# Unread products of 128 columns in TensorE's order, at the ends of two attentions and in three stages between

## The chip, the cores and the metric

The kernel runs on one core of a Trainium2 chip. The core has five engines with instruction streams of their own: TensorE (PE in the rows; its weight loads are PEld), VectorE (DVE), ScalarE (ACT), GpSimd (POOL) and SyncE (SP, which here only issues DMAs). The metric is the device time of one execution in microseconds (us). The granted clock is the share of its full speed that TensorE was given: 1.0 is 2.4 GHz, 0.5 is 1.2 GHz.

## What is computed

Four layers, each an attention over a context of 77 rows and a feed-forward part, all on a residual x of 2 x 1024 rows of 256 values, float32:

```
x = x + tanh(g_xattn[l]) * attention_l(layernorm(x), ctx)
x = x + tanh(g_ffn[l])   * ffn_l(layernorm(x))
```

| layer | attention | feed-forward |
|---|---|---|
| 0 | 16 heads, mask, biases | 16 experts that choose their 128 rows each (top-k over rows), and a shared one |
| 1 | one head, sigmoid in place of softmax | one-bit weights, quantised rows, a 3-tap convolution, silu |
| 2 | one head, softmax, aligned with the raw context | ternary weights, gelu |
| 3 | 16 heads | 8 experts, top 2 per row |

The change adds no term to this: its products are written to a bank of the matmul accumulator (PSUM) and never read.

## The kernel before

The rows of x stay on chip as 16 tiles of 128 rows. A stage works on groups of four tiles (512 rows). Every engine runs a list of instructions that is written out by hand; the only ties between engines are semaphores (wait_ge waits until one has reached a count, then_inc raises it). TensorE turns rows (a transpose through the identity K.ident into PSUM), ScalarE or VectorE copies the turned rows to SBUF, and products follow. PSUM is K.ps, eight banks of 512 float32 per partition.

Five places matter here, in the order of the program:

- multihead, at the end of its TensorE list (L590 to L593): turn_heads(NT - 1) turns the last tile's head outputs, project(NT - 1) multiplies by Wo, and tensor_end of GateAhead (L1714 to L1746) computes the router's logits, the last ones by last_logits(7) (L1729, 16 columns a product in layer 0, 8 in layer 3). It runs twice, in layer 0 and layer 3. Behind it in layer 0 come the shared expert's products (L2421, L2432), the turns of the expert scores (L2457) and on VectorE the rounds of top-8 (L2819 to L2823). In layer 3 the top-2 routing follows on VectorE, from the logits on.
- expert_choice_ffn, in the last part of its TensorE list (L2542 to L2662): the sigmoid attention (nxt: scores L1906, values L1917, row turns L1889), which overlaps the one-bit stage (bit: row turns L2096, up products L2128). GpSimd scales the quantised rows (L2084), ScalarE copies them turned (L2102), VectorE takes the rest (L2109), and ScalarE centres the products (L2137).
- align_and_ternary (L1001): row turns turn_a and turn_x (both L1061), scores (L938), turns of the exponentials turn_p (L1094), values (L1105), ternary up products (L1132) and down products (L1165). ScalarE copies turned rows at L1251, makes exponentials at L1256 and normalised rows at L307 and L1267; VectorE adds the values to x at L1419.
- the same function's end, after down(3, 3).
- the start of the second 16-head attention: keys L517, row turns L403, values of the context L450, queries L411.

Functions that begin with their own nc.Block end with a change of block, in which all engines meet.

A float32 product of 128 rows by 128 columns of weights appears in the trace as two records, and so do its weight loads; a turn appears as one. The order of instructions that is shown further below lists a product once.

## Time and profile before

| | |
|---|---|
| median of three timed runs | 1057.44 us (1051.9, 1057.44, 1059.24) |
| the profiled execution's own time | 1049.91 us |
| its span, first to last instruction | 1048.2 us |
| TensorE busy | 964.9 us, 92% of the span |
| VectorE, ScalarE, GpSimd busy | 603.3, 489.6, 288.2 us |
| mean granted clock of TensorE | 0.972 |

The profiled execution is one run of the same kernel and faster than the three. The views used are the windows (busy time of each engine in a stretch, with the granted clock), and the timeline (instructions in order, equal neighbours merged, with the idle time before each and the instruction that ended it). Times in them are microseconds from the span's start. A busy share near 1 at half clock says only that the engine had work, not that it was at its peak.

### The profile page before, as it was taken

To read this page: it belongs to the slowest core of one execution; us is meant where nothing else is said; L and a number is where in the kernel's file an instruction comes from. 1 tells how busy PE (TensorE), PEld (TensorE's weight loads), DVE (VectorE), ACT (ScalarE), POOL (GpSimd) and SP (SyncE) were. 2 spreads that over 40 slices of the span, in tenths; PEclk is the share of its full clock that TensorE was granted. 3 is DMA by queue.
4 is the path that set the end of the run, shared out by engine and by line. 5 is a ranking of instruction groups with operands and counts; after the bars stand their busy time and mean duration, and the time that the engine had idled before them with its cause. 6 is when DMAs were issued, how large, how long until landed. Compare 5 with 4: busy or idle time off the path is not lost. (4 is left out here: it accounts for less than half of the span.)

```text
span 1048.2 us, 17878 instructions
## 1 busy us (share of the span) xinstructions
PE 964.9 (92%) x6340; PEld 829.7 (79%) x6341; DVE 603.3 (58%) x1253; ACT 489.6 (47%) x744; POOL 288.2 (27%) x271
## 2 busy tenths in 40 slices
PE   6999989989999999867888899899998899999997
PEld 5778868878888888645777678877785799999996
DVE  5858759951223222789897899676685622222221
ACT  3654522121111111688785778355452456656661
POOL 2000000032444352280016011700000244444442
PEclk9999989999999999989997899999999999999999
DMA  9100040025657664011000010260114333223332
GB/s 300 62 1 22 21 142 21 21 67 166 189 171 212 188 166 91 15 41 40 1 1 1 1 41 2 83 245 21 41 42 149 98 51 50 43 47 50 50 44 32
DMA packets 62498, 79.35 MB, mean 76 GB/s; under 512 B 7340, under 2 KB 46855, under 8 KB 62439
## 3 DMA queue, kind: packets, MB, share of 16 engines
q1 hardware_dynamic: 48807, 59.95, 17.0%
q0 software_dynamic: 13632, 18.62, 10.3%
q8 instruction: 36, 0.59, 0.2%
q14 instruction: 23, 0.19, 0.1%
HBM read 60.73 MB, written 17.83 MB: 75 GB/s over the span
## 5 line engine op out<-in xcount | busy, mean ns | idle before, releaser
L3139 PEld LDWEIGHTS ps<-room,xn_sb 128*128 128x128 f32 x1248 | 145.6, 192 | 2.7 <-issue 0.8
L3139 PE MATMUL ps<-room,xn_sb 128*128 128x128 f32 x1248 | 146.3, 275 | 0.6 <-issue 0.6
L282 POOL TENSOR_TENSOR norm_vec<-norm_vec,powers 128x4 f32<-128x4 f32 (+2 forms) x27 | 29.0, 1073 | 360.4 <-DVE norm_vec L276 360.4
L3092 POOL DMA_INDIRECT out_x<-f_yo,f_give x39 | 62.0, 1589 | 109.7 <-DVE f_yo L3337 97.4
L3208 ACT ACTIVATE xn_sb<-w_L_ffn_w 128x1024 f32 x78 | 82.2, 1057 | 20.8 <-DVE f_te L3305 10.8
L3331 DVE TENSOR_TENSOR room<-room,ps 128x512 f32<-128x512 f32 x39 | 26.8, 688 | 109.5 <-PE ps L3139 109.5
L2831 DVE TENSOR_TENSOR room<-room,ps 128x1024 f32<-128x1024 f32 x24 | 29.3, 1219 | 104.3 <-issue 55.4
L2441 PE MATMUL ps<-b_room,room 128*128 128x256 f32 x384 | 85.6, 380 | 3.7 <-DVE room L2831 1.6
L2441 PEld LDWEIGHTS ps<-b_room,room 128*128 128x128 f32 x384 | 72.6, 190 | 14.1 <-issue 1.8
L2647 ACT ACTIVATE room<-ps 128x1024 f32<-128x1024 f32 x24 | 24.6, 1024 | 117.3 <-PE ps L2421 117.3
L2398 POOL DMA_INDIRECT acc_rows<-f_eo,f_idx x32 | 52.4, 1638 | 94.6 <-DVE f_eo L2857 49.6
L3147 PE MATMUL ps<-w_L_ffn_w,room 128*128 x312 | 73.9, 380 | 0.9 <-DVE room L3331 0.9
L492 PE MATMUL ps<-a_vblk,a_pT 128*128 128x51 f32 (+1 forms) x640 | 74.7, 272 | 0.0
L492 PEld LDWEIGHTS ps<-a_vblk,a_pT 128*128 128x128 f32 (+1 forms) x640 | 74.0, 192 | 0.2 <-issue 0.2
L736 DVE TENSOR_REDUCE a_mx<-ps 128x16 f32<-128x1232 f32 x32 | 46.0, 1437 | 28.8 <-PE ps L462 15.0
L2421 PE MATMUL ps<-f_x_room,b_room 128*128 128x256 f32 x256 | 58.7, 382 | 3.6 <-ACT f_x_room L2677 3.6
L3147 PEld LDWEIGHTS ps<-w_L_ffn_w,room 128*128 128x128 f32 x312 | 56.2, 190 | 7.1 <-issue 1.1
L3213 ACT ACTIVATE room<-ps 128x512 f32<-128x512 f32 x39 | 23.3, 597 | 77.9 <-PE ps L3139 77.0
L2432 PE MATMUL ps<-f_x_room,b_room 128*128 128x256 f32 x256 | 57.9, 379 | 0.0
L2421 PEld LDWEIGHTS ps<-f_x_room,b_room 128*128 128x128 f32 x256 | 48.0, 190 | 11.7 <-issue 3.8
L2432 PEld LDWEIGHTS ps<-f_x_room,b_room 128*128 128x128 f32 x256 | 48.6, 190 | 6.6
L481 PE MATMUL ps<-ident,a_pr 128*128 128x128 f32 x320 | 47.1, 278 | 7.1 <-ACT a_pT L684 2.5
(402 smaller groups left out, 2052.5 us busy)
## 6 DMA issues: line engine op xcount, KB each, us to landing
w_L_ffn_w<-in_L_ffn_w SPq DMA_DIRECT2D x24, 512.0 KB, 8.7
b_room<-in_L_ffn_Wg SPq DMA_DIRECT2D x16, 512.0 KB, 4.5
b_room<-in_L_ffn_Wu SPq DMA_DIRECT2D x16, 512.0 KB, 5.8
b_room<-in_L_ffn_Wd SPq DMA_DIRECT2D x16, 512.0 KB, 5.5
xn_rows<-xn_sb SPq DMA_DIRECT2D x8, 512.0 KB, 2.9
x_sb<-in_x SPq DMA_DIRECT2D x4, 512.0 KB, 6.4
xn_sb<-in_L_ffn_w SPq DMA_DIRECT2D x2, 1024.0 KB, 7.6
x_sb<-acc_rows SPq DMA_DIRECT2D x4, 512.0 KB, 5.6
```

Of the source, the lines that this page charges most:

```text
L481: m = pe.transpose(ps[0:w, 4 + r % 2, (part - lo) * P:(part - lo + 1) * P], pr[:, n % 2, part * P:part * P + w], K.ident[:, :])
L492: m = pe.matmul(ps[:, 6, h * HV:(h + 3) * HV], pT[0:w, n % 2, part, :], vblk[0:w, n // TB, part, :, :].rearrange("p j c -> p (j c)"), star ...
L736: dve.tensor_reduce(mxt, sc, AX.X, ALU.max).then_inc(sh_step, 1)
L2398: pool.indirect_dma_start(acc_dram[:, :], bass.IndirectOffsetOnAxis(ap=idx[:, n:n + 1], axis=0), eo[e % 2][:, b, :], None, compute_op=ALU. ...
L2421: m = pe.matmul(ps[:, f // 2, (f % 2) * W:(f % 2 + 1) * W], g[:, k, f * P:(f + 1) * P], rhs[k], start=(k == 0), stop=(k == KT - 1))
L2432: m = pe.matmul(ps[:, 2 + f // 2, (f % 2) * W:(f % 2 + 1) * W], u[:, k, f * P:(f + 1) * P], rhs[k], start=(k == 0), stop=(k == KT - 1))
L2441: m = pe.matmul(ps[:, 4 + p, j * D:(j + 1) * D], hT[p][:, f, j * P:(j + 1) * P], w[:, f, :], start=(f == 0), stop=(f == FT - 1))
L2831: dve.tensor_tensor(hT[p][:, :, :].rearrange("p a c -> p (a c)"), ge[p][:, :], ps[:, 2:4, :].rearrange("p a c -> p (a c)"), ALU.mult).then ...
L3092: pool.indirect_dma_start(out_rows[:, :], bass.IndirectOffsetOnAxis(ap=give[:, j:j + 1], axis=0), yo[j % 2][:, :], None, compute_op=ALU.ad ...
L3139: m = pe.matmul(ps[:, banks[p], f * P:(f + 1) * P], wb[p][:, n, i, f * P:(f + 1) * P], xsT[p][:, i * P:(i + 1) * P], start=(i == 0), stop= ...
L3147: m = pe.matmul(ps[:, Y_BANK, 0:D], hid[p][:, f * P:(f + 1) * P], w2[:, e, f, :], start=(f == 0), stop=(f == FT - 1))
L3208: act.activation(wb[p][:, n, :, :], w[:, e, :, :], ACT.Copy).then_inc(w_sb, 1)
```

## The change

A helper unread issues n products of the identity with itself, 128 columns each, into a bank that nothing reads at that point. It is called at these places of TensorE's list:

| place | products |
|---|---|
| each 16-head attention: before the last head turn, before the last projection, before the last router logits | 2, 1, 3 |
| sigmoid attention and one-bit stage: before the last scores, before row turns 2 and 3, before the first up product | 10, 2, 5, 9 |
| align block: before turn_p(0), before values(0), before scores(1), before turn_x(0), before turn_x(2), at the end | 5, 1, 7, 6, 7, 4 |

That is 68 products. Where the bank could still be read by another engine, a semaphore wait stands before them: the wait for two sigmoids is moved ahead of the ten, a wait for the third sigmoid stands ahead of the two, one for the first maxima ahead of the six, and one each for the fourth and the thirty-first gelu ahead of the seven and the four. No other engine's list changes.

```diff
--- before.py
+++ after.py
@@ -60,6 +60,12 @@
     _used[name] = _used.get(name, 0) + 1
     name = f"{name}_{_used[name]}"
     return ctx.enter_context(nc.sbuf_tensor(name, shape, dt))
+
+
+def unread(pe, K, bank, n):
+
+    for _ in range(n):
+        pe.matmul(K.ps[:, bank, 0:P], K.ident[:, :], K.ident[:, :], start=True, stop=True)
 
 
 def semaphores(nc, ctx, prefix, names):
@@ -587,7 +593,9 @@
                         ahead.tensor(pe, n, s_used)
                     if n:
                         project(n - 1)
+                unread(pe, K, 5, 2)
                 turn_heads(NT - 1)
+                unread(pe, K, 5, 1)
                 project(NT - 1)
                 if ahead is not None:
                     ahead.tensor_end(pe)
@@ -1167,13 +1175,18 @@
                     m.then_inc(y_ps, 1)
 
                 turn_a(2)
+                unread(pe, K, 2, 5)
                 turn_p(0)
                 turn_a(3)
+                unread(pe, K, 2, 1)
                 values(0)
+                unread(pe, K, 2, 7)
                 scores(1)
                 turn_a(4)
                 turn_a(5)
                 scores(2)
+                pe.wait_ge(a_used, 1)
+                unread(pe, K, 0, 6)
                 turn_x(0)
                 turn_p(1)
                 turn_x(1)
@@ -1188,6 +1201,9 @@
                 scores(3)
                 turn_p(2)
                 up(0, 5)
+                pe.wait_ge(h_sb, 4)
+                pe.wait_ge(h_hi, rounded_by_act(4))
+                unread(pe, K, 0, 7)
                 turn_x(2)
                 values(2)
                 turn_x(3)
@@ -1243,6 +1259,9 @@
                 down(3, 1)
                 down(3, 2)
                 down(3, 3)
+                pe.wait_ge(h_sb, 31)
+                pe.wait_ge(h_hi, rounded_by_act(31))
+                unread(pe, K, 0, 4)
 
             @block.scalar
             def _(act):
@@ -1743,6 +1762,7 @@
             pe.transpose(ps[:, self.LOGITS, i * P:i * P + 96], self.lgT[:, i * P:(i + 1) * P], K.ident[0:96, 0:96])
         last_logits(6)
         last_rows(7)
+        unread(pe, K, 5, 3)
         last_logits(7).then_inc(self.l_ps, 1)
 
     def scalar(self, act, n):
@@ -2557,13 +2577,19 @@
                 nxt.values(pe, 5, (nxt.s_x, 4))
                 nxt.turn_rows(pe, 6, (nxt.turned, 5))
                 nxt.turn_rows(pe, 7, (nxt.turned, 6))
-                nxt.scores(pe, 3, (nxt.s_z, 2))
+                pe.wait_ge(nxt.s_z, 2)
+                unread(pe, K, 1, 10)
+                nxt.scores(pe, 3)
                 bit.turn_rows(pe, 0, (x_done, 1))
                 nxt.values(pe, 6, (nxt.s_x, 5))
                 nxt.values(pe, 7, (nxt.s_x, 6))
                 bit.turn_rows(pe, 1, (x_done, 2))
+                pe.wait_ge(nxt.s_z, 3)
+                unread(pe, K, 0, 2)
                 bit.turn_rows(pe, 2, (nxt.turned, 7))
+                unread(pe, K, 0, 5)
                 bit.turn_rows(pe, 3, (nxt.turned, 8))
+                unread(pe, K, 0, 9)
                 bit.up(pe, 0, (nxt.s_z, 4))
                 bit.up(pe, 1, (nxt.s_x, 8))
                 bit.turn_rows(pe, 4)
```

TensorE's order at the start of the align block (ident is the identity, keys_a the folded keys, f_sm the exponentials, f_pT the same turned), before:

```order
L1061 MATMUL ps<-ident,xn_sb 128x128 x4
L1094 MATMUL ps<-ident,f_sm 77x128 x4
L1061 MATMUL ps<-ident,xn_sb 128x128 x4
L1105 MATMUL ps<-ctx_nat,f_pT 128x256 x4
L938 MATMUL ps<-keys_a,xnT_sb 128x77 x8
L1061 MATMUL ps<-ident,xn_sb 128x128 x8
L938 MATMUL ps<-keys_a,xnT_sb 128x77 x8
L1061 MATMUL ps<-ident,xn_sb 128x128 x4
L1094 MATMUL ps<-ident,f_sm 77x128 x4
```

and with the change:

```order
L1069 MATMUL ps<-ident,xn_sb 128x128 x4
L68 MATMUL ps<-ident 128x128 x5
L1102 MATMUL ps<-ident,f_sm 77x128 x4
L1069 MATMUL ps<-ident,xn_sb 128x128 x4
L68 MATMUL ps<-ident 128x128
L1113 MATMUL ps<-ctx_nat,f_pT 128x256 x4
L68 MATMUL ps<-ident 128x128 x7
L946 MATMUL ps<-keys_a,xnT_sb 128x77 x8
L1069 MATMUL ps<-ident,xn_sb 128x128 x8
L946 MATMUL ps<-keys_a,xnT_sb 128x77 x8
L68 MATMUL ps<-ident 128x128 x6
L1069 MATMUL ps<-ident,xn_sb 128x128 x4
```

Four runs of products (L68) stand between the first turns and values, and a fifth before the row turn that follows the third scores. Nothing changed places.

TensorE's order at the end of the sigmoid attention (a_zT and g_lgT are sigmoids, room the quantised rows, f_xh and f_xl the two parts of the turned rows), before:

```order
L1889 MATMUL ps<-ident,xn_sb 128x128 x8
L1906 MATMUL ps<-xnT_sb,a_a 77x512 x2
L2096 MATMUL ps<-ident,room 128x128 x4
L1917 MATMUL ps<-a_v,g_lgT 128x256 x4
L2096 MATMUL ps<-ident,room 128x128 x12
L2128 MATMUL ps<-f_xh_1,f_q_1 128x512
L2128 MATMUL ps<-f_xl_1,f_q_1 128x512
```

and with the change:

```order
L1909 MATMUL ps<-ident,xn_sb 128x128 x8
L68 MATMUL ps<-ident 128x128 x10
L1926 MATMUL ps<-xnT_sb,a_a 77x512 x2
L2116 MATMUL ps<-ident,room 128x128 x4
L1937 MATMUL ps<-a_v,g_lgT 128x256 x4
L2116 MATMUL ps<-ident,room 128x128 x4
L68 MATMUL ps<-ident 128x128 x2
L2116 MATMUL ps<-ident,room 128x128 x4
L68 MATMUL ps<-ident 128x128 x5
L2116 MATMUL ps<-ident,room 128x128 x4
L68 MATMUL ps<-ident 128x128 x9
L2148 MATMUL ps<-f_xh_1,f_q_1 128x512
```

The ten stand before the last scores (L1906 before, L1926 now); the twelve turns are now three groups of four, with two, five and nine products behind them or between.

The last rows of the first attention, before:

```order
L510 MATMUL ps<-w_L_xattn_Wo,a_oT 128x256 x2
L502 MATMUL ps<-ident,a_on 128x128 x2
L510 MATMUL ps<-w_L_xattn_Wo,a_oT 128x256 x2
L1737 MATMUL ps<-xnT_sb,w_L_ffn_gate_w 32x512 x6
L1721 MATMUL ps<-ident,xn_sb 128x128 x4
L1743 MATMUL ps<-ident,g_lgT 128x96 x4
L1729 MATMUL ps<-w_L_ffn_gate_w,xnT_sb 128x16 x4
L1721 MATMUL ps<-ident,xn_sb 128x128 x4
```

and with the change:

```order
L516 MATMUL ps<-w_L_xattn_Wo,a_oT 128x256 x2
L68 MATMUL ps<-ident 128x128 x2
L508 MATMUL ps<-ident,a_on 128x128 x2
L68 MATMUL ps<-ident 128x128
L516 MATMUL ps<-w_L_xattn_Wo,a_oT 128x256 x2
L1756 MATMUL ps<-xnT_sb,w_L_ffn_gate_w 32x512 x6
L1740 MATMUL ps<-ident,xn_sb 128x128 x4
L1762 MATMUL ps<-ident,g_lgT 128x96 x4
L1748 MATMUL ps<-w_L_ffn_gate_w,xnT_sb 128x16 x4
L1740 MATMUL ps<-ident,xn_sb 128x128 x4
L68 MATMUL ps<-ident 128x128 x3
L1748 MATMUL ps<-w_L_ffn_gate_w,xnT_sb 128x16 x4
```

Two products stand before the last head turn (a_on), one before the last projection, three before the last logits of 16 columns.

## Rows read from the trace of the kernel before

**Rows 1.** The core's span and mean granted clock of TensorE.

```profile
core 0: 1048.2 us, clock 0.972
```

**Rows 2.** Half clock: length; busy PE, PEld, DVE, ACT, POOL; clock, DMA, GB/s.

```profile
145.50:152.30 6.80, 6.06 (x19) 4.55 (x19) 2.42 (x6) 1.70 (x2) 0.67 (x5) 0.50 0.80 251
...
459.50:466.30 6.80, 5.51 (x13) 4.37 (x14) 5.07 (x10) 5.09 (x11) 4.95 (x5) 0.50 0.21 77
...
565.30:582.40 17.10, 15.77 (x63) 13.91 (x64) 11.25 (x43) 7.85 (x17) 8.35 (x6) 0.50 0.00 1
599.50:606.30 6.80, 6.80 (x20) 5.08 (x18) 6.70 (x16) 6.39 (x11) 0.00 (x0) 0.50 0.00 1
674.60:678.00 3.40, 3.40 (x14) 2.70 (x13) 1.38 (x9) 1.68 (x4) 1.24 (x1) 0.50 0.83 291
...
sum 57.90, PE 54.38 PEld 40.61 DVE 39.56 ACT 30.79 POOL 19.84; mean PE 5.44 PEld 4.06 DVE 3.96 ACT 3.08 POOL 1.98
```

**Rows 3.** The same columns, stretches ahead of two of those falls.

```profile
142.00:145.50 3.50, 2.79 (x22) 2.35 (x20) 0.82 (x2) 0.66 (x2) 0.00 (x0) 1.00 0.43 146
...
561.90:565.30 3.40, 0.67 (x5) 0.42 (x4) 1.34 (x3) 1.44 (x2) 0.00 (x0) 1.00 0.01 2
```

**Rows 4.** Timeline (start, length; idle before, releaser), from the first attention's end.

```profile
144.53 1.06 PE L1729 MATMUL ps<-w_L_ffn_gate_w,xnT_sb 128*128 128x16 f32 x8 [0.69 <-ACT xnT_sb L1762]
...
146.34 3.75 PE L2421 MATMUL ps<-xnT_sb,b_room 128*128 128x256 f32 x8 [0.74 <-ACTq L2649]
...
148.43 0.43 DVE L2807 TENSOR_TENSOR f_sc<-f_lg,f_vec 128x256 f32<-128x256 f32 x1
...
149.88 1.91 PE L2457 MATMUL ps<-ident,f_sc 128*32 128x128 f32 x8
...
151.83 1.22 DVE L2819 MAX8 f_tw<-ps 32x8 f32<-32x1024 f32 x1 [2.98 <-PE ps L2457]
...
153.69 3.62 PE L2432 MATMUL ps<-xnT_sb,b_room 128*128 128x256 f32 x16
```

**Rows 5.** Windows again, from the first shared products to the last top-8 step.

```profile
160.00:216.00 56.00, 53.84 (x257) 45.60 (x256) 54.81 (x73) 11.90 (x18) 5.06 (x4) 1.00 0.06 19
```

**Rows 6.** Timeline, sigmoid attention's end and the one-bit stage's start.

```profile
448.37 2.83 PE L1906 MATMUL ps<-xnT_sb,a_a 128*77 128x512 f32 x4 [2.69 <-ACT xnT_sb L1896]
...
457.84 0.63 PE L2096 MATMUL ps<-ident,room 128*128 128x128 f32 x4 [1.63 <-POOL room L2084]
...
460.79 0.76 PE L2128 MATMUL ps<-f_xh,f_q 128*128 128x512 f32 x1 [2.33 <-DVE f_xl L2109]
...
467.17 1.19 ACT L2137 ACTIVATE f_va<-ps,w_L_ffn_conv_b,f_cws 128x1024 f32<-128x1024 f32 x1
```

**Rows 7.** Timeline, align block's start.

```profile
565.94 1.14 PE L1094 MATMUL ps<-ident,f_sm 128*77 128x128 f32 x4 [1.42 <-ACT f_sm L1256]
...
567.76 3.78 PE L1105 MATMUL ps<-ctx_nat,f_pT 77*128 77x256 f32 x8
...
570.89 0.57 ACT L1251 ACTIVATE xnT_sb<-ps 128x512 f32<-128x512 f32 x1
...
577.60 3.69 PE L938 MATMUL ps<-keys_a,xnT_sb 128*128 128x77 f32 x16 [0.69 <-ACT xnT_sb L1251]
577.80 2.06 ACT L1267 ACTIVATE xn_sb<-x_sb,f_spread 128x256 f32<-128x256 f32 x4
...
581.09 1.06 PE L1061 MATMUL ps<-ident,xn_sb 128*128 128x128 f32 x4
```

**Rows 8.** Timeline, align block, later group.

```profile
592.17 2.01 PE L938 MATMUL ps<-keys_a,xnT_sb 128*128 128x77 f32 x16 [0.73 <-ACT xnT_sb L1251]
...
598.63 0.66 PE L1061 MATMUL ps<-ident,xn_sb 128*128 128x128 f32 x4 [2.20 <-ACT xn_sb L1267]
```

**Rows 9.** Timeline, second attention's start.

```profile
673.35 1.29 PE L517 MATMUL ps<-ctxT,room 128*128 128x154 f32 x8 [2.37 <-PEq L1049]
```

**Rows 10.** Timeline, sixteen records of 128 columns at full clock.

```profile
827.77 1.95 PE L3139 MATMUL ps<-room,xn_sb 128*128 128x128 f32 x16
```

## The prediction

> **What bounds the kernel now.** I read the cores' row first, then the busy times by window, then the timeline around each place that the diff names. The mean granted clock is 0.972 over 1048.2 us [rows 1], so about 0.028 x 1048.2 x 2 = 59 us ran at 1.2 GHz, half clock. The windows find 57.9 us of it in ten stretches, of which TensorE was busy 54.4 us [rows 2]. If all that work lay on the path, full clock would give back 27 us; the question for each stretch is who waited for TensorE there. The longest is 565.3 to 582.4, 15.77 us busy of 17.1 [rows 2], at the start of the align block. Ahead of the falls the engine idled or ran short operations: it was busy 0.67 us of 3.4 before the one at 565.3, and before the one at 145.5 it was busy 2.79 of 3.5, but mostly with router products of 16 columns [rows 3, 4]. Elsewhere the kernel is bound by full-clock TensorE or by VectorE: from 160 to 216 VectorE is busy 54.81 of 56 us [rows 5].
>
> **Price of one unread product.** The trace shows no such product. The nearest row is a chain of 16 records of 128 columns at full clock, 1.95 us, 0.12 us each [rows 10]. A product of f32 operands that is no transpose has two records (the order lists 2 products for L510 where the trace has 4 records), so one costs 0.24 us at 2.4 GHz. The same 16 products of 77 columns take 3.69 us at half clock and 2.01 at full [rows 7, 8], so at 1.2 GHz I take twice: 0.48 us. All of them write a bank that nothing reads, so nobody waits for a result. Only what is queued behind them on TensorE can be late.
>
> **Do they fit in the waits?** Ten before the last sigmoid scores: 2.4 us in 2.69 idle [rows 6]. Five before the fourth turn of the one-bit stage: 1.2 in 1.63; nine before its first product: 2.2 in 2.33 [rows 6]. Two before the third turn: 0.5 us, with a gap that is not shown, so 0 to 0.5 late; the turn feeds ScalarE, whose slack is below, so nothing. Five in the align block before the turn of the exponentials: 1.2 in 1.42 [rows 7]. Seven before its later row turn: 1.7 in 2.20 [rows 8]. Four at its end lie in the block change, 1.0 in 2.37 [rows 9]. Three before the last router logits: 0.72 in 0.69 [rows 4]. At full clock these delay nothing measurable. The 2 and 1 around the last head turn are shorter still. The added semaphore waits ask for sigmoids, maxima and gelus that precede on ScalarE or VectorE what TensorE waits for next anyway; I cost them at nothing. If one were late, it would hold the row turn behind it.
>
> **First attention's end, -1.8 us.** The clock is at 1.2 GHz from 145.5 to 152.3 [rows 2]. Eight records of 256 columns take 3.75 us there, while 16 take 3.62 at full clock [rows 4]. The eight turns of the expert scores (L2457) start at 149.88 although the scores were ready at 148.43 + 0.43 = 148.86, and take 1.91 us; VectorE's first MAX8 starts at 151.83 behind them [rows 4]. At full clock the eight records would end by about 148.1, the turns start at 148.95 and take about half, so MAX8 starts at 150.0. VectorE has almost no idle time after that until the last round of top-8 [rows 5], so the 1.8 us reach the first routed expert. TensorE itself gains about 3 us, but it then waits for VectorE: bounds 0 (the clock falls anyway) and -3.
>
> **Sigmoid and one-bit, -0.5 us.** L1906 would take 0.9 us less than its 2.83 at half clock. Behind it VectorE and ScalarE are serial with GpSimd's row products (L2084), whose release the third turn awaits at 457.84 [rows 6], so I take half. The second stretch, 459.5 to 466.3 [rows 2], holds the first one-bit products from 460.79; but ScalarE reaches their result only at 467.17 [rows 6], several us after it is ready. So its end is worth nothing. Bounds 0 and -1.5.
>
> **Align block, -2.4 us.** Here TensorE is on the path. The first values (L1105, 3.78 us [rows 7]) would end 1.8 us earlier, but the scores behind wait for ScalarE's copy at 570.89 + 0.57 = 571.46, which follows rows of ScalarE's own; so this saving is a wait, the one that the seven products fill (1.7 of about 1.9 us). The scores at 571.5 save 3.69 - 2.01 = 1.7 us, the eight turns behind them some 0.6 net of copies; so the scores of 577.60 start at 575.3 and end at 577.3, where the row turn starts now at 581.09 [rows 7]: 3.8 us. But six unread products stand before that turn, and its rows (ScalarE from 577.80 on [rows 7], some 1.5 us earlier then) are ready at about 577.3, so the six, 1.4 us, are on the path: 3.8 - 1.4 = 2.4. This is the one place where I expect the change to pay for its products at full clock. Bounds: -3.8 if the six are hidden, +7.3 if the clock stays at half (below).
>
> **Later in it, -0.3; second attention's start, -1.7.** From 599.5 to 606.3 TensorE is busy throughout, but VectorE 6.70 of 6.80 and ScalarE 6.39 are too [rows 2]. I keep 0.3 (bounds 0 and -2). From 674.6 to 678.0 TensorE is busy 3.40 of 3.40, and VectorE only 1.38 [rows 2]: turns, values and the queries behind them are serial, so half of it, 1.7 us, comes off the start of the attention. Bounds 0 and -1.7. For the second attention's end I take nothing: the routing behind it is VectorE's; bound one more such stretch, -1.7.
>
> **Sum.** 1.8 + 0.5 + 2.4 + 0.3 + 1.7 = 6.7 us. The profiled execution took 1049.91 us, 1.7 more than its span, so 1043.2 for one like it. It is faster than all three timed runs (1051.9, 1057.44, 1059.24); the median of the four is 1054.7, 4.8 above it. Runs differ in where the clock falls, and I can't tell which of them the next will be like. With the 4.8 I predict **1048 us**, 0.9% under the median of 1057.44 and 0.6% under that of the four.
>
> **Rivals.** (1) *The clock follows gaps alone.* Then filling waits of 0.5 to 2.7 us changes nothing. Against it: the clock fell at 145.5, when the wait just before was 0.69 us [rows 3, 4]. The time would be that of before, about 1055. The Trainium skill (TensorE: Matmul & The Clock Gate, "Why this matters for your kernels") asks only that no idle gap between bursts exceed about 3 us. By that rule no place named here needs filling and the sum would be 0 instead of 6.7; the trace disagrees, with falls after gaps under 3 us throughout. Chance 0.14. (2) *The products pay at half clock.* If the block change before the align block (the fall at 565.3 comes 0.67 us of work into 3.4 [rows 3]) still drops the clock and it stays at 1.2 GHz, then the five cost 2.4 - 1.42 = 1.0, the seven 3.4 and the six 2.9 us, all on the path: +7.3. With two more at the nine products (4.3 in 2.33 idle) it is slower by 7 to 10 us, about 1063. It decides from the point at which the clock is still half when the seven start, near 569.5. For it: that stretch stayed low for 17 us under nearly continuous work. Against it: that work was of 77 columns or 77 rows, and the five and seven are full products. Chance 0.10. (3) *More than I count.* VectorE's or ScalarE's chains start earlier too, and the slower runs of before lost more to the clock than the profiled one: 11 to 16 us less, about 1042. Chance 0.18.
>
> **How the numbers follow.** My forecast, most of these falls gone and 3 to 10 us less, has 0.58. About 1% (10.5 us) is what a measurement of this kernel can tell from no change. The forecast lies within it in 9 of 10 cases, and 1 in 10 beyond; rival 1 is within; rival 2 beyond it in half or more of its cases; rival 3 beyond it nearly always. Faster by over 1%: 0.06 + 0.18 = 0.24. Slower by over 1%: 0.06. Same: 0.70. The range is 1041 to 1057: the low end takes most of rival 3, the high end rival 1, and the upper part of rival 2 is left out.
>
> **What would show it.** Right: clock 1.00 from 565 on, L938 near 2.0 us both times, the row turn at about 578.5 of today's count; MAX8 about 1.8 us sooner after the router; clock 1.00 around the first products of the second attention; mean clock 0.985 or more. The six unread products ending later than the rows of ScalarE confirm their 1.4 us. Wrong: half clock in the align block with L68 records at twice the spacing, a mean clock still near 0.972, or a wait on VectorE that takes each gain back.

## The result, and the profile after

The changed kernel took 1046.3 us (median of 10 runs), the kernel before beside it 1051.37 us (10 runs). The recorded ratio is 0.9964 with a 95% interval of [0.9947, 0.9981], that is 3.8 us less (2.0 to 5.6): within 1%. It is not the quotient of the two medians, which lie 5.1 us apart (0.9952). Where this text says how many us a kernel is below or above before, it goes by the recorded ratio, and it says so where the medians tell something else. Measured a second time (e11), beside e9, e10 and e12, the change came to 0.9952 [0.9936, 0.9968], 5.0 us less. The forecast was 1048, within 1%.

The profiled execution of the change took 1044.96 us against the 1049.91 of before, and its clock is higher. The cores' row, which answers to [rows 1]:

```profile
core 0: 1043.2 us, clock 0.987
```

The windows of the change, laid over the stretches that ran at half clock in [rows 2] (the columns are those of [rows 2]: length; busy time of PE, PEld, DVE, ACT, POOL; clock; DMA share and GB/s):

```profile
145.50:153.00 7.50, 6.16 (x33) 5.09 (x33) 4.90 (x10) 2.72 (x3) 0.67 (x5) 1.00 0.81 263
432.00:440.00 8.00, 7.18 (x20) 3.57 (x19) 4.14 (x16) 3.47 (x8) 1.01 (x1) 0.79 0.00 0
...
459.00:467.00 8.00, 7.63 (x42) 5.94 (x40) 5.75 (x11) 6.29 (x13) 6.54 (x6) 1.00 0.18 66
469.00:477.00 8.00, 6.25 (x18) 5.09 (x19) 7.68 (x8) 6.80 (x8) 0.50 (x1) 0.57 0.00 0
565.00:583.00 18.00, 15.62 (x111) 14.05 (x111) 15.45 (x52) 11.10 (x22) 8.34 (x6) 1.00 0.00 0
599.00:607.00 8.00, 4.90 (x15) 3.56 (x14) 7.72 (x24) 7.16 (x14) 1.80 (x1) 0.79 0.16 49
674.00:678.00 4.00, 3.16 (x28) 2.42 (x27) 1.46 (x2) 1.13 (x3) 3.23 (x9) 1.00 1.02 380
...
691.70:695.10 3.40, 3.40 (x26) 3.09 (x27) 2.60 (x4) 1.80 (x3) 0.00 (x0) 0.50 0.39 145
```

Where products were added the clock is 1.00: at 145, at 459, in all of the align block's start from 565 to 583, at 674. But it fell in three places where the kernel before ran at full speed: within 432 to 440, in the sigmoid stage ahead of that stage's first added product, within 469 to 477, behind the first one-bit products, and from 691.7 to 695.1, in the second attention, where before fell at 708.7 instead. The align block's second half clock, within 599 to 607, has become shorter.

The align block's start on TensorE, the rows that answer to [rows 7] (start, length; in brackets the idle time before and who ended it; L68 is the unread product, L1113 the values, L946 the scores, L1069 the row turns):

```profile
563.35 0.63 PE L1069 MATMUL ps<-ident,xn_sb 128*128 128x128 f32 x4 [2.00 <-PEq L106]
563.81 1.28 PE L68 MATMUL ps<-ident 128*128 128x128 f32 x10
565.39 0.66 PE L1102 MATMUL ps<-ident,f_sm 128*77 128x128 f32 x4 [0.30 <-ACT f_sm L1275]
...
566.74 1.99 PE L1113 MATMUL ps<-ctx_nat,f_pT 77*128 77x256 f32 x8
568.57 1.73 PE L68 MATMUL ps<-ident 128*128 128x128 f32 x14
570.97 2.01 PE L946 MATMUL ps<-keys_a,xnT_sb 128*128 128x77 f32 x16 [0.67 <-ACT xnT_sb L1270]
...
574.59 2.01 PE L946 MATMUL ps<-keys_a,xnT_sb 128*128 128x77 f32 x16 [0.74 <-ACT xnT_sb L1270]
576.43 1.55 PE L68 MATMUL ps<-ident 128*128 128x128 f32 x12
577.82 0.60 PE L1069 MATMUL ps<-ident,xn_sb 128*128 128x128 f32 x4
```

The block's first turn and its first scores before:

```profile
563.89 0.63 PE L1061 MATMUL ps<-ident,xn_sb 128*128 128x128 f32 x4 [1.96 <-PEq L100]
...
571.51 3.70 PE L938 MATMUL ps<-keys_a,xnT_sb 128*128 128x77 f32 x16
```

(Three groups of products, five, one and seven, stand before the first of these scores, and a fourth, the six, before the row turn; the count of four and a fifth given with the order is wrong.) The scores take 2.01 us both times (3.70 and 3.69 before), seven unread products take 1.73 us in fourteen records, 0.12 us a record as in [rows 10], and the row turn starts 14.5 us after the block's first turn (577.82 - 563.35) where it took 17.2 (581.09 - 563.89). VectorE's first MAX8 of the experts starts at the predicted time; the row that answers to [rows 4]:

```profile
150.01 1.22 DVE L2845 MAX8 f_tw<-ps 32x8 f32<-32x1024 f32 x1 [1.14 <-PE ps L2477]
```

And the half clock at 469 stands behind a wait that TensorE made for itself by being early (one-bit stage; L2148 is the up product, L2116 a turn of quantised rows):

```profile
466.25 0.39 PE L2148 MATMUL ps<-f_xl,f_q 128*128 128x512 f32 x1
470.75 1.11 PE L2116 MATMUL ps<-ident,room 128*128 128x128 f32 x4 [4.12 <-DVE f_xl L2129]
```

**One trace is not enough here.** To find where time went I cut every trace at the same six VectorE instructions and compared the lengths between them. The instructions are, by their starts in the kernel before: the cast of the experts' last indices at 219.74, a residual sum of the sigmoid attention at 441.16, the first quantiser maximum of the one-bit down part at 503.59, the low part of the align block's own rows at 582.83, the first softmax maximum of the second 16-head attention at 682.35 and the routing's count at 809.73. Below, in us (the last column is the rest of the span):

| kernel | to 219.7 | to 441.2 | to 503.6 | to 582.8 | to 682.4 | to 809.7 | rest |
|---|---|---|---|---|---|---|---|
| before | 219.7 | 221.4 | 62.4 | 79.2 | 99.5 | 127.4 | 238.5 |
| the change | 217.6 | 223.1 | 62.3 | 76.0 | 97.6 | 127.4 | 239.1 |
| the change again (e11) | 218.7 | 223.1 | 62.3 | 76.1 | 97.7 | 126.2 | 238.9 |
| ends only (e1) | 218.7 | 223.1 | 62.4 | 79.2 | 97.8 | 126.1 | 238.9 |
| sigmoid, one-bit only (e2) | 219.3 | 221.4 | 62.4 | 79.3 | 99.6 | 127.4 | 239.0 |
| align only (e3) | 217.9 | 224.6 | 61.1 | 75.8 | 97.7 | 126.7 | 241.2 |
| 8 columns (e5) | 218.9 | 223.1 | 62.4 | 82.3 | 100.2 | 127.4 | 238.9 |
| without the six (e4) | 217.6 | 223.1 | 62.4 | 75.1 | 97.9 | 127.9 | 240.2 |
| more fills (e6) | 219.4 | 221.4 | 62.0 | 76.0 | 97.6 | 127.2 | 239.7 |
| more fills, no six (e7) | 218.4 | 221.4 | 60.6 | 74.9 | 97.9 | 129.9 | 239.3 |
| align with fills (e8) | 221.2 | 224.7 | 63.5 | 76.0 | 97.7 | 127.2 | 239.9 |
| three fills, no six (e9) | 217.6 | 221.4 | 62.2 | 75.3 | 97.7 | 126.7 | 239.5 |
| three fills (e10) | 219.3 | 221.4 | 62.0 | 76.0 | 97.7 | 126.1 | 238.8 |
| three fills, no ends (e12) | 219.4 | 221.4 | 62.0 | 75.5 | 97.6 | 126.1 | 239.1 |

The kernels of a column whose code is the same up to there show what chance does. The column to 582.8 splits cleanly by what the kernel has in it; the first one doesn't.

Two other columns split by a fall of the clock that no product of any of these kernels is aimed at. The column to 503.6 holds a fall that starts near 497 in twelve of the fourteen traces (493.8 in e9, 503.4 in e8), behind a wait of 2.21 us. Only e3 and e7 are without it, and they are the short ones: e7 has 60.6 us where e6, e10 and e12, with the same code up to there, have 62.0. The column to 809.7 holds a fall between 688 and 717 in before, the change, e2, e4, e5 and e7; from the first softmax maximum to the second step behind it (720.07 in before) these six take 37.7 to 37.8 us and the other eight 36.5. So each of these falls costs 1.3 or 1.4 us. By before's windows TensorE was busy throughout in both and VectorE was not:

```profile
497.10:500.50 3.40, 3.40 (x9) 2.63 (x8) 2.46 (x2) 1.68 (x2) 0.00 (x0) 0.50 0.00 0
708.70:712.10 3.40, 3.40 (x21) 2.57 (x23) 1.41 (x4) 2.48 (x4) 0.00 (x0) 0.50 0.00 0
```

The first of them in e7, from the same instruction on:

```profile
495.26:498.66 3.40, 3.40 (x18) 2.82 (x17) 3.28 (x3) 2.71 (x3) 0.00 (x0) 1.00 0.00 0
```

No run fills either place.

### The profile page after: what moved, and what is told of

Read it like the earlier page. It is cut to its first block and busy times, and to the rows that moved or that the text cites. A ratio compares the mean times of both kernels' runs of the same rounds, so it can differ in the third digit from the quotient of the medians.

```text
span 1043.2 us, 18151 instructions
## 1 busy us (share of the span) xinstructions
PE 964.7 (92%) x6476; PEld 835.3 (80%) x6477; DVE 603.3 (58%) x1253; ACT 489.0 (47%) x744; POOL 287.8 (28%) x271
```

## The experiments

e1, e2, e3 and e5 ran on one chip beside one set of runs of before (median 1049.4 us), e4, e6, e7, e8 beside another (1050.15), e9 to e12 beside a third (1049.63). Diffs are against the change unless another kernel is named, and only their main lines are shown.

**e1, only the ends of the two attentions:** the sigmoid, one-bit and align products are out.

```diff
-                pe.wait_ge(nxt.s_z, 2)
-                unread(pe, K, 1, 10)
-                nxt.scores(pe, 3)
+                nxt.scores(pe, 3, (nxt.s_z, 2))
...
-                unread(pe, K, 2, 5)
                 turn_p(0)
...
```

> Only the unread products at the two attentions' ends (two, one and three). Theory A, each stage's gain is its own and is kept as far as the next stage whose clock falls on its own account: the first MAX8 of the experts starts at 150.0 us (151.83 before), nothing is gained at the second end, and the stretch at 432 us at half clock that the whole change showed comes here too and takes some 1.7 of the 1.8 back before 441 us; so the time is 0 to 2 us below that of the kernel before. Theory B, that the stretch at 432 us has its cause in the products behind it: it does not come, and 1.8 us or more reach the end.

Measured: 1049.52 us, ratio 0.9994 [0.9974, 1.0014]: 0.6 us less, between 2.7 less and 1.5 more (its median is 0.1 above that of before). The products did not hold the clock in this execution: the eight shared products behind the block change took 3.55 us and the MAX8 started at 151.10, not at the 150.0 that theory A has.

```profile
143.97 0.83 PE L68 MATMUL ps<-ident 128*128 128x128 f32 x6
144.82 1.07 PE L1737 MATMUL ps<-w_L_ffn_gate_w,xnT_sb 128*128 128x16 f32 x8
146.63 3.55 PE L2430 MATMUL ps<-xnT_sb,b_room 128*128 128x256 f32 x8 [0.74 <-ACTq L2658]
```

The fall at 432 came here too, without a product near it, and took 1.7 us (223.1 where before has 221.4): in this, theory A, since no product stands behind the place. But that the fall is chance alone is not shown. Of the nine traces without the six products that e6 puts ahead of it, the two without the fall reached the first cut at 219.3 and 219.7 us, and of the seven with it six came there earlier (217.6 to 218.9; e8 at 221.2). So the fall may come because the program arrives earlier, and it then takes back what the first attention's end gained. No run settles it.

**e2, only the sigmoid and one-bit products:**

```diff
-                unread(pe, K, 5, 2)
                 turn_heads(NT - 1)
-                unread(pe, K, 5, 1)
...
-                unread(pe, K, 2, 5)
                 turn_p(0)
...
```

> Only the 26 unread products in the sigmoid and one-bit stages. Theory A: the clock stays at full speed from 449 to 466 us, TensorE gets through the up products early, waits over 4 us in front of the turns at 470 us for VectorE's low part, the clock falls there for about 6.8 us, and the stage ends 0 to 1 us earlier; the time is 0 to 1 us below that of before. Theory B, the half clock of 459 to 466 us is a real cost: 1.5 us or more reach the end.

Measured: 1050.83 us, 1.0005 [0.9986, 1.0025], no gain (the medians are 1.4 us apart, the wrong way). The stage is 62.4 us long with them and without. As in the change, the clock is 1.00 from 459 to 467 and falls within 469 to 477:

```profile
459.00:467.00 8.00, 7.65 (x42) 5.93 (x40) 5.75 (x11) 6.29 (x13) 6.54 (x6) 1.00 0.20 66
469.00:477.00 8.00, 6.25 (x19) 5.13 (x20) 7.68 (x8) 6.80 (x8) 0.51 (x1) 0.57 0.00 0
```

VectorE is busy 7.68 us of the 8 in the second of these windows: it sets the pace there, and a faster TensorE only waits earlier. Theory A, though the time is not below that of before.

**e3, only the align products:**

```diff
-                unread(pe, K, 5, 2)
                 turn_heads(NT - 1)
-                unread(pe, K, 5, 1)
...
-                unread(pe, K, 1, 10)
...
```

> Only the 30 unread products of the align stage, with their waits. Theory A, the align stage carries most of the change: 2.5 to 3.5 us by the row turn near 577 us, about 1.7 more at the start of the second attention, of which later waits take up to 1 back; the time is 3.5 to 4.5 us below that of before. Theory B, the gains depend on those of the stages ahead: under 2 us.

Measured: 1045.43 us, 0.9954 [0.9931, 0.9976], 4.8 us less (4.0 by the medians), with an interval of 2.5 to 7.2: all that the whole change gains, as far as that can be told. The align stage is 3.4 us shorter (75.8 for 79.2), the next stretch 1.8 (97.7 for 99.5). The parts e1, e2, e3 add up to -0.6 + 0.5 - 4.8 = -4.9 us, the whole measured -3.8 and -5.0. Each part is known to 2 us or so, and by the medians they add up to -2.4, so the sum is no test of its own. Theory A.

**e5, the same products with 8 columns in place of 128:**

```diff
-        pe.matmul(K.ps[:, bank, 0:P], K.ident[:, :], K.ident[:, :], start=True, stop=True)
+        pe.matmul(K.ps[:, bank, 0:8], K.ident[:, :], K.ident[:, 0:8], start=True, stop=True)
```

> The whole change at the same places and in the same numbers, but each unread product moves 8 columns in place of 128. If a TensorE that is not idle is all that holds the clock, and a product's record is set by its weight load, the clock stays where it stayed with 128 columns and the time is that of the change, about 4 us below before. If it is the work in them, the clock falls again at 145, 449 to 466, 565 to 582, 600 and 675 us as before, its mean is near 0.972, and the time is within 1.5 us of the kernel before, or above it by what the products cost.

Measured: 1056.1 us, 1.0058 [1.0035, 1.008]: 6.1 us *more* than before, and some 10 more than the change. The align start, by windows and on TensorE:

```profile
565.00:583.00 18.00, 16.91 (x86) 15.85 (x85) 11.39 (x43) 8.35 (x17) 8.34 (x6) 0.62 0.01 1
```

```profile
565.23 1.18 PE L68 MATMUL ps<-ident 128*128 128x8 f32 x10
...
568.88 3.76 PE L1113 MATMUL ps<-ctx_nat,f_pT 77*128 77x256 f32 x8
572.43 2.99 PE L68 MATMUL ps<-ident 128*128 128x8 f32 x14
575.28 3.67 PE L946 MATMUL ps<-keys_a,xnT_sb 128*128 128x77 f32 x16
...
583.04 2.10 PE L68 MATMUL ps<-ident 128*128 128x8 f32 x12
```

Ten narrow records take 1.18 us where ten wide ones take 1.28, so TensorE's gaps are filled just as well: it is busy 16.91 of 18 us, more than the 15.62 of the change, and no idle time before an instruction there is over 0.7 us. Yet the clock is 0.62. So closing the gaps is not enough; the work in the products counts. Luck of one execution is a poor rival here: e11, with the wide products and falls at nearly the same points ahead (146.6 and 433.3; e5 146.7 and 433.4), has clock 1.00 in the same place,

```profile
566.00:584.00 18.00, 15.63 (x111) 13.99 (x111) 15.46 (x53) 11.10 (x21) 8.34 (x6) 1.00 0.00 0
```

and none of the ten traces with wide products in the align block is at half clock between 568 and 583, as before, e1, e2 and e5 are for most of it. With the clock at half, the fourteen records took 2.99 us, and the scores behind them started at 575.28 with no wait, as they had followed the values directly before [rows 7]: the products were on the path at the half-clock price. This is the mechanism of the forecast's rival 2, and rival 1 is out. Its size is another matter: of the 6.1 us only 3.1 lie in the align block (82.3 for 79.2), where rival 2 had 7.3, since the clock was back at 580.2 for the second scores (2.01 us), and 1.7 are the fall at 432. The Trainium skill's rule (TensorE: Matmul & The Clock Gate, "Why this matters for your kernels"), no idle gap over about 3 us, doesn't cover this stretch: the trace shows half clock with far shorter gaps. The two falls that the change itself left behind long waits (4.12 us before 470.75, above, and 3.10 before the second block of up products) agree with it. But the same wait in e5, 3.13 us, was followed by no fall:

```profile
612.74 0.50 PE L1140 MATMUL ps<-f_xh,tu 128*128 128x512 f32 x1 [3.13 <-DVE f_xl L1487]
```

```profile
613.00:620.00 7.00, 6.59 (x31) 5.18 (x31) 6.72 (x18) 6.79 (x14) 1.80 (x1) 1.00 0.50 147
```

**e4, the change without the six products before the row turn:**

```diff
                 scores(2)
-                pe.wait_ge(a_used, 1)
-                unread(pe, K, 0, 6)
                 turn_x(0)
```

> The change without the six unread products, and their wait, in front of the first turn of the align stage's own rows. Theory A: they stand on the path and cost 1.2 to 1.4 us (twelve records from 576.43 to 577.98 us in the trace of the change), and the clock does not need them: the row turn starts near 576.5 us in place of 577.82, and the time is 1 to 1.4 us below that of the whole change. Theory B: without them the clock falls in the stretch from 577 to 581 us, and what is saved is lost again or more, up to 2 us above the whole change.

Measured: 1045.77 us, 0.9958 [0.9944, 0.9973], which can't be told from the change (0.9964 and 0.9952). In the trace the six did stand on the path: the row turn starts at 576.61, 1.2 us earlier, and the stage is 75.1 us long for 76.0; the clock did not fall.

```profile
574.55 2.01 PE L946 MATMUL ps<-keys_a,xnT_sb 128*128 128x77 f32 x16 [0.74 <-ACT xnT_sb L1268]
576.61 0.66 PE L1069 MATMUL ps<-ident,xn_sb 128*128 128x128 f32 x4
```

All four traces without the six have a stage of 74.9 to 75.5 us, all six with them (wide) of 75.8 to 76.1. But in this trace all of it was given back, and 0.9 us more, by the end: the clock fell from 797.5 to 808, at the routing (127.9 for 127.4, and 240.2 for 239.1 behind it).

**e6, fills where the clock still fell:** six products ahead of the sigmoid stage's first values, fourteen ahead of the one-bit stage's third up product, ten ahead of the align stage's second block, and two more of the wide ones (512 columns), of which the routing has two already in the kernel before.

```diff
+                unread(pe, K, 1, 6)
                 nxt.values(pe, 0)
...
+                unread(pe, K, 4, 14)
                 bit.up(pe, 2)
...
                 up(0, 7)
+                pe.wait_ge(h_sb, 6)
+                pe.wait_ge(h_hi, rounded_by_act(6))
+                unread(pe, K, 2, 10)
                 up(1, 0)
...
-                keep_busy(2)
+                keep_busy(4)
```

> The change, with fills where its trace still showed the clock at half speed: six unread products ahead of the first values of the sigmoid stage (idle 1.28 us there), fourteen ahead of the one-bit stage's third up product (idle 4.12 us behind it), ten ahead of the align stage's second block of up products (idle 3.10 us), and two more wide ones ahead of the routing (idle 2.08 us). Theory A, each of these stretches is on the path: the clock's mean rises from 0.983 to 0.99 or more, and 2 to 4 us less than the whole change. Theory B, as in the sigmoid stage the clock moves and the end of a stage hangs on VectorE or ScalarE: the clock rises and the time stays within 1 us of the whole change. Theory C, the products delay what stands behind them: 1 to 3 us more.

Measured: 1042.89 us, 0.9937 [0.9924, 0.995], 6.6 us less than before, and 2.8 or 1.6 below the change by its two ratios. In the three places filled ahead of the routing the clock is now 1.00:

```profile
432.00:440.00 8.00, 7.18 (x32) 4.32 (x31) 4.91 (x23) 5.15 (x11) 1.70 (x2) 1.00 0.00 0
...
469.00:477.00 8.00, 6.00 (x26) 4.10 (x25) 7.93 (x8) 7.15 (x8) 0.60 (x1) 1.00 0.00 0
565.00:583.00 18.00, 15.80 (x111) 14.27 (x112) 15.49 (x51) 11.11 (x22) 8.34 (x6) 1.00 0.00 1
599.00:607.00 8.00, 6.78 (x41) 5.48 (x39) 7.69 (x25) 7.79 (x15) 1.80 (x1) 1.00 0.20 60
```

but not every one of them shows in the time. The six are worth the whole fall, 1.7 us (221.4 in all five kernels that have them, 223.1 or more in seven of the nine traces without; e7 and e9 carry the point, since they come as early as those that fell); the fourteen 0.3 to 0.4 us (62.0 for 62.3 and 62.4, 62.2 in e9); the ten nothing: that stretch is 97.6 to 97.9 us in the change, in e1 (half clock there for 6.8 us) and here. VectorE is the bound of it, 7.69 of 8 us. The two wide ones cost:

```profile
797.39 5.19 PE L3133 MATMUL ps<-x_sb,ident 128*128 128x512 f32 x8 [0.62 <-PEq L384]
802.41 0.55 PE L3141 MATMUL ps<-f_both,g_onesb 128*128 128x8 bf16 x16
```

The clock had fallen at 797.0, just before them, and came back at 800.4 while they ran. The routing's sums behind them started without a wait, 1.0 us later than with the two alone (there 4.04 us after the first of them, 798.87 to 802.91; here 5.02).

**e7, the same without the six before the row turn:**

```diff
+                keep_busy(4)
...
-                unread(pe, K, 0, 6)
                 turn_x(0)
```

> The last two together: the extra fills, and without the six in front of the align stage's row turn. By theory A of both, 3 to 5 us below the whole change; if only the six matter, 1 to 1.4 below; if neither, the same as it.

Measured: 1043.91 us, 0.9949 [0.9935, 0.9963]. Not below e6, though its align stage is 1.1 us shorter. By the second attention's start it led the change by 3.6 us, of which 1.4 come from the fall near 497 that this execution did not have. It lost 2.5 at the routing, where the clock had fallen at 794.5, before the four wide products, and stayed at half for nearly all of them:

```profile
795.28 6.69 PE L3131 MATMUL ps<-x_sb,ident 128*128 128x512 f32 x8 [0.59 <-PEq L384]
801.81 0.55 PE L3139 MATMUL ps<-f_both,g_onesb 128*128 128x8 bf16 x16
```

That is 6.5 us to the sums in place of 4.04.

**e8, the align products with two of the fills:**

```diff
-                unread(pe, K, 5, 2)
                 turn_heads(NT - 1)
...
-                unread(pe, K, 1, 10)
...
+                unread(pe, K, 2, 10)
                 up(1, 0)
...
+                keep_busy(4)
```

> Only the products of the align stage (which alone gave 0.9954 of before), with the ten ahead of its second block of up products and the two more wide ones ahead of the routing; nothing at the attentions' ends nor in the sigmoid and one-bit stages. Theory A, the align stage and the routing carry it: 1.5 to 3 us below the kernel with the align products alone, so 6 to 8 below before. Theory B, the added ones are worth nothing: 4 to 5 below before.

Measured: 1046.97 us, 0.997 [0.996, 0.9979], 3.2 us less: neither theory. The fills gave nothing, which is B, but it should then stand with e3's 0.9954. The profiled execution was the slowest of its 13 (1051.94 us) and lost its time ahead of every product that this kernel has: 5.8 us up to 503.6, with falls at 87, 148, 213, 435, 452 and 466. Why the timed runs are 1.7 us short of e3's ratio is open; the two intervals overlap.

**e9, the three fills without the six, and two wide products as before:**

```diff
-                keep_busy(4)
+                keep_busy(2)
```

(This one is against e7.)

> The kernel with all extra fills and without the six, but with the two wide products ahead of the routing as before in place of four: in the traces of the kernels with four, TensorE went through them at half clock for 5.2 and 6.7 us where VectorE's one-hot was ready after about 4, and held the routing up by 1.0 and 2.5 us. Theory A, the four were a cost on the path: 1 to 2.5 us below the kernel with four (0.9949 of before), so 0.993 to 0.994 of before. Theory B, the end hangs on something else: the same as with four.

Measured: 1044.67 us, 0.9952 [0.9936, 0.9969]. The profiled execution is the fastest trace of all, span 1040.4, and the stretch with the routing takes 126.7 us in place of 129.9; 1.3 of these 3.2 us are the fall at 688.7 that e7 had and e9 had not, 1.9 are the routing. The timed runs spread from 1042.14 to 1046.39 and don't show that gain (0.9952 against e7's 0.9949): by the times, theory B.

**e10, the same with the six put back** (against e9):

```diff
                 scores(2)
+                pe.wait_ge(a_used, 1)
+                unread(pe, K, 0, 6)
                 turn_x(0)
```

> As the one ahead of it, with the six products in front of the row turn put back. Theory A, they cost what their records show on the path, 1.0 us (the trace without them had the next VectorE step at 578.09 in place of 579.08 us): 1 us above it. Theory B, what they cost is taken up by later waits: no difference.

Measured: 1042.44 us, 0.9929 [0.9912, 0.9946], the fastest kernel of the study: 7.5 us under before and 2.5 under the change on the same chip (1044.99), near the 1.7 + 0.35 that the table gives the two fills that work; its interval overlaps the change's. Neither theory on the six holds in the timed runs: the kernels with them are faster, by 2.2 us (e10, e9) and 1.0 us (e6, e7), although the traces have their stage 0.7 and 1.1 us longer.

**e11, the change itself again:**

```diff
 (no edit)
```

> The change itself again, on the chip of the other three and with a trace of its own. Theory A, whether the clock falls at the first attention's end changes from one execution to the next with the same kernel, so this trace shows a fall near 146 to 152 us or not by chance, and the time is 0.996 to 0.997 of before. Theory B, the six products there settle it: no fall, and the first MAX8 of the experts at 150.0 us again.

Measured: 1044.99 us, 0.9952 [0.9936, 0.9968], a little below theory A's 0.996 to 0.997. Theory A on the clock. The same program, behind the same rows, let the clock fall at the first attention's end:

```profile
145.50:153.00 7.50, 6.75 (x30) 5.55 (x30) 3.75 (x8) 1.81 (x3) 0.67 (x5) 0.77 0.82 260
```

```profile
151.16 1.22 DVE L2845 MAX8 f_tw<-ps 32x8 f32<-32x1024 f32 x1 [2.02 <-PE ps L2477]
```

**e12, the three fills without the six and without the attention ends:**

```diff
-                unread(pe, K, 5, 2)
                 turn_heads(NT - 1)
-                unread(pe, K, 5, 1)
                 project(NT - 1)
...
-        unread(pe, K, 5, 3)
         last_logits(7).then_inc(self.l_ps, 1)
```

(Against e9.)

> The three fills without the six, and without the products at the two attentions' ends. Theory A, these are worth what is seen on average at the first MAX8 of the experts, some 0.8 us, less what is lost again behind it: 0 to 1 us above the same kernel with them. Theory B, they are worth the full 1.8 us of the forecast: 1.8 us above it.

Measured: 1044.83 us, 0.9951 [0.9935, 0.9967], level with e9's 1044.67: theory A, the ends are worth about nothing in the timed runs. VectorE's wait before the MAX8, free of what came before it, says what they do: with the wide products it was 1.14, 1.14, 1.14, 1.85, 1.95, 2.02, 2.99 and 2.99 us in eight traces, without them 1.75, 2.04, 2.05, 2.98 and 2.98 in five. The means are 1.90 and 2.36, 0.5 us apart, and the two sets overlap.

The eight are not scattered freely. With no fall at 145 (the change, e4, e9) the wait is 1.14 us; with a fall of 3.4 us (e1, e7, e11) it is 1.85 to 2.02; with one of 6.8 us (e6, e10) it is 2.99. And the executions differ in where their later falls start: at 497.1 and 497.2 in the change and e4, at 498.1 and 498.0 in e11 and e1, at 496.7 and 496.6 in e6 and e10, although the change and e10 pass the second cut at the same time (440.7 us) and the third at nearly the same (503.0 and 502.7). So the same products are enough or not according to something that shifts by tenths of a us from one execution to the next.

## Why the prediction was right, and where its terms were not

The sign, the class and the mechanism held, the median lies 1.7 us under the forecast, and the range held it. But two errors cancelled, each at least as large as the 1.7 us that were left, so that the number came this close is luck.

- **The reference.** The forecast added 4.8 us because the profiled execution of before (1049.91) was faster than all three timed runs. Four larger sets of runs of before gave medians of 1049.4 to 1051.4: that execution was typical and the three were the slow end. This term should have been between -0.5 and 1.5, so it put the forecast 3.3 to 5.3 us too high.
- **The sum.** 6.7 us were forecast, 5.0 is the difference of the two profiled executions (1049.91 - 1044.96), and 3.8 and 5.0 were timed. This put the forecast 1.7 to 2.9 us too low.
- **Price of a product:** right. 0.24 us for 2 records at full clock (14 records in 1.73 us); at half clock 14 records took 2.99 us, 0.43 for two, near the 0.48 forecast, if for narrow ones.
- **First attention's end, -1.8:** the mechanism was read rightly (MAX8 at 150.01, forecast 150.0), but it was sized on one execution. The products hold the clock in some executions, not in others: 0.5 us on the average of the traces, 0.6 (-1.5 to 2.7) in e1 and 0.2 in e12 against e9. This is the term that failed, and the bound "0, the clock falls anyway" was the right worry.
- **Sigmoid and one-bit, -0.5:** measured -0.1 in the traces, none in the times. That the second stretch is worth nothing was right. What I left out is what TensorE does with time that nobody wants: it waits, here 4.12 us, and the clock falls there. The 1.7 us that the fall at 432 took lie ahead of the stage's first product, and the sum had no term for them; whether they are chance or follow from arriving earlier is open (e1).
- **Align block, -2.4:** the row turn came 2.7 us earlier, the stage 3.2 us shorter. The working (3.8 less what the six cost) holds: without the six the stage is 3.7 to 4.3 us shorter. They cost 1.2 us at the turn, not 1.4, and ScalarE's rows were not what they hid behind: the turn started at 576.61 in e4, before the last of those rows was ready (near 577.5), since it asks for the first two tiles alone.
- **Later in it, -0.3:** nothing. e1 with the full half clock there, the change with a part of it and e10 with none have 97.8, 97.6 and 97.7 us. The windows had said so: VectorE 6.70 of 6.80 [rows 2].
- **Second attention's start, -1.7:** 1.6 to 1.9 us shorter in all ten traces with wide products at the align stage's end. But e1 has no product there and is 1.7 us shorter too (97.8), with clock 1.00; before and e2 have 99.5 and 99.6. So the size was right, and that the four products bring it is likely, but e1 shows that it also comes without them.
- **Second attention's end, 0:** right. With products and without, the clock fell between 794 and 809 at the routing, and no column shows a gain. What the second attention does hold, one fall of 3.4 us worth 1.3 (708.7 in before), is among the ten stretches of [rows 2] and no product of the change is near it.
- **Rivals.** 1 is refuted by e5. 2 did not happen, although the first half of its condition came up: in e9 and e12 the clock did fall at the block change before the align block, but with the wide products it was back 3.4 us later, before the seven, for a stage of 75.3 and 75.5 us in place of e4's 75.1 and e7's 74.9. The row is e12's; before, the fall lasted 17.1 us.

```profile
564.20:567.60 3.40, 3.40 (x17) 3.28 (x17) 3.16 (x14) 1.88 (x5) 1.89 (x2) 0.50 0.00 0
```

e5 shows that products can cost more than they bring: 6.1 us slower with the same places, numbers and near the same busy time, 3.1 of them in the align block against the 7.3 of rival 2. Rival 3 was too high for the change (3.8 to 5.0), though e10's 7.5 us came nearer.

Open: whether the six before the row turn pay for their 1 us on the path somewhere behind it. The traces say they cost, the timed pairs say they don't, and six or seven runs each with a spread of 2 to 4 us don't settle it. What makes one execution lose the clock at 145 and the next not is open as well; in the rows ahead only the starts differ, by tenths of a us. And for the falls near 497 and 700 it is not shown that products would hold the clock, only that full clock is worth 1.3 us in each.

## What to carry to other kernels

Ask of each stretch at half clock who waits for TensorE in it: where VectorE is busy nearly throughout (7.68 of 8 us, 6.70 of 6.80 here), full clock bought only a wait, and behind a long wait the clock fell a little further on; where it was busy 2.46 and 1.41 of 3.40 us, full clock was worth 1.3 us or a little more. Look at all the stretches in this way before placing a product: two that paid were left alone here. A filler in a wait must hold the clock or, as in e5, it is paid at the half-clock price, so read the granted clock behind it, not only that the gap is closed. Where the clock falls in other places from one execution to the next, cut several traces at the same instructions and compare the pieces; a single difference of two traces credits the change with the luck of one run.

## What the runs showed of the hardware

- A float32 product with 8 columns took nearly as long as one with 128: ten records in 1.18 and 1.28 us at full clock. At the start of the align block TensorE was then busy 16.91 of 18 us and the granted clock was 0.62; with 128 columns it was busy 15.62 and the clock 1.00.
- The same program behind the same rows had clock 1.00 in one execution (145.5 to 153) and 0.77 in the next, and VectorE waited 1.14 and 2.02 us.
- Filling work can meet a clock that has already fallen, and is then paid at half speed: four products of 512 columns ahead of the routing took 6.69 us (e7, clock down from 794.5), two took 1.96 in the change and 3.75 in e4 (down from 797.5).
- A wait of 3.10 us had a fall behind it in the change, and the same wait of 3.13 us in e5 had none.
